# A head's output rows leave PSUM through ScalarE and a buffer, and VectorE adds the buffer in the next head

**Profile.** How to read it: one execution, slowest core, us unless ns; L and a number is a source line. 1 busy time by engine, 2 the same in 40 slices (tenths; PEclk the granted TensorE clock), 3 DMA queues, 4 the chain that set the end, 5 groups by cost and what they waited for, 6 DMA issues and landing times. The chain is left out here.

```text
span 1177.1 us, 33134 instructions
## 1 busy us (share of the span) xinstructions
PE 1043.9 (89%) x13096; PEld 752.7 (64%) x13096; DVE 825.4 (70%) x1330; ACT 514.1 (44%) x978; POOL 285.2 (24%) x191
## 2 busy tenths in 40 slices
PE   5638989898989999998989898989898986799997
PEld 5317676767676767676767667676767675544445
DVE  5798586777768595959595958585858583657672
ACT  1124636454554545354636463636363633142320
POOL 3004141423323132414150504141414140000000
PEclk9968999999999999999999998989898989599999
DMA  3046241405141413232233313142423200035551
GB/s 127 1 165 199 103 122 52 139 29 132 41 131 49 116 58 107 70 97 75 92 88 77 100 65 112 53 113 52 112 53 126 85 0 6 13 135 189 185 191 36
DMA packets 45047, 108.83 MB, mean 92 GB/s; under 512 B 7104, under 2 KB 20928, under 8 KB 45024
## 3 DMA queue, kind: packets, MB, share of 16 engines
q1 hardware_dynamic: 45024, 108.52, 30.2%
HBM read 103.13 MB, written 5.37 MB: 92 GB/s over the span
## 5 line engine op out<-in xcount | busy, mean ns | idle before, releaser
L353 POOL TENSOR_TENSOR KQ<-dec,Q 128x512 f32<-128x512 f32 x128 | 196.8, 1548 | 616.7 <-ACT Q L408 451.6
L602 DVE TENSOR_TENSOR KQ<-dec,K 128x1024 f32<-128x1024 f32 x128 | 180.3, 1409 | 0.0
L790 PE MATMUL pX<-hT,wh 128*128 128x512 f32 x256 | 125.9, 616 | 16.5 <-DVE K L576 14.2
L872 PE MATMUL pM<-X,A 64*64 64x64 f32 x3072 | 120.7, 232 | 21.7 <-ACT X L464 13.3
L872 PEld LDWEIGHTS pM<-X,A 64*64 64x64 f32 x3072 | 109.7, 146 | 33.3 <-issue 33.3
L576 DVE SCALAR_TENSOR_TENSOR K<-pX,cw,K 128x1020 f32<-128x1020 f32 (+2 forms) x48 | 61.2, 1274 | 95.2 <-ACT K L404 94.5
L464 ACT COPY X<-pM 128x256 f32<-128x256 f32 x192 | 69.9, 373 | 129.7 <-PE pM L892 122.5
L839 PE MATMUL pX<-KQ 128*64 128x64 f32 x3072 | 114.7, 233 | 1.4 <-POOL KQ L353 0.9
L649 DVE STREAM_TRANSPOSE XT<-X 128x256 f32<-128x256 f32 x160 | 70.1, 443 | 56.7 <-ACT X L464 55.4
L839 PEld LDWEIGHTS pX<-KQ 128*64 128x64 f32 x3072 | 104.2, 146 | 6.6 <-DVE KQ L602 1.1
L892 PE MATMUL pM<-M,XT 64*64 64x64 f32 x2560 | 91.8, 221 | 0.0
(11 more groups left out here) (215 smaller groups left out, 1771.5 us busy)
## 6 DMA issues: line engine op xcount, KB each, us to landing
dec<-decay_dram SPq DMA_DIRECT2D x128, 512.0 KB
cwb<-route_dram SPq DMA_DIRECT2D x32, 512.0 KB, 3.8
wh<-Wh_dram SPq DMA_DIRECT2D x16, 512.0 KB, 3.3
decay_dram<-dec SPq DMA_DIRECT2D x8, 512.0 KB, 7.0
w<-w_dram SPq DMA_DIRECT2D x64, 64.0 KB, 1.9
wo<-Wo_dram SPq DMA_DIRECT2D x16, 128.0 KB, 2.0
dec<-wmod_dram SPq DMA_DIRECT2D x1, 1536.0 KB, 6.6
x<-x_dram SPq DMA_DIRECT2D x1, 1024.0 KB, 9.1
```

The costliest lines, as they stand in the source:

```text
L353: pool.tensor_tensor(later(KQ[:, lv % 2, 1, :], s), later(dec[:, lv, :], s), later(Q[:, :], s), ALU.mult).then_inc(s_qscaled, 1)
L602: dve.tensor_tensor(KQ[:, lv % 2, 0, :], dec[:, lv, :], K[:, :], ALU.mult).then_inc(s_scaled, 1)
L790: last = pe.matmul(ps[:, t0:t1], wh[:, k, c, :], hT[:, c, t0:t1], start=c == 0, stop=c == DC - 1)
L872: last = pe.matmul(pFirst[g][r, c], A[r, lv, n, :], X[r, n, :], start=True, stop=True)
```

**Timings so far.**

- Time, median of 3 runs: 1182.06 us (1173.97 to 1183.23)
- The profiled execution: 1178.88 us, span 1177.1 us
- TensorE (PE) busy: 1043.9 us, 89%
- VectorE (DVE) busy: 825.4 us, 70%
- ScalarE (ACT) busy: 514.1 us, 44%
- GpSimd (POOL) busy: 285.2 us, 24%
- Mean granted TensorE clock: 0.951 of full speed

**Reference program.**

```python
y = o * jax.nn.silu(gate)
y = y * jax.lax.rsqrt(jnp.mean(y * y, -1, keepdims=True) + EPS) * norm_w
return y.reshape(B, T, H * DV) @ Wo        # a sum over the 16 heads
...
h = _layernorm(x, axis=-1) * (1 + ca) + sa
x = x + ga * _L0_attn_ref(h, ...)
h = _layernorm(x, axis=-1) * (1 + cb) + sb
x = x + gb * _L0_ffn_ref(h, ...)
```

**Change tried.**

`add_head` is taken out of VectorE's program. ScalarE gets `take_rows` at the end of its part of a head: eight copies out of `pM`, each multiplied by its column of `fr`, into a new buffer `rowsb` in SBUF (8 blocks of 256 columns); the semaphore `s_acc` now comes from these. VectorE adds the whole buffer to `attn` in one operation, `add_rows`, in the next head, behind `turn_across`; head 0 adds zeros, and one more call behind the loop adds the rows of the last head. ScalarE waits on `s_added` before it overwrites the buffer.

```diff
+            rowsb = hb("rowsb", [P, NB, D])
...
-            s_acc = hsem("s_acc", 2)
+            s_acc, s_added = hsem("s_acc", 2), hsem("s_added", 1)
...
-                    for t in (A, AqD, AqX, XC):
+                    for t in (A, AqD, AqX, XC, rowsb):
                         last = pool.memset(t, 0.0)
...
+                    def take_rows(h, k):
+
+                        act.wait_ge(s_ow, nth(s_ow, h, k + 1))
+                        if k == 0:
+                            act.wait_ge(s_ms, nth(s_ms, h, 5))
+                            act.wait_ge(s_added, nth(s_added, h, 1))
+                        for n in range(4 * k, 4 * k + 4):
+                            last = act.mul(rowsb[:, n, :], pM[:, n * D:(n + 1) * D], fr[:, n:n + 1])
+                        last.then_inc(s_acc, 1)
...
                             gate(h + 1)
                             silu(h + 1, 2, V[:, :])
+                        take_rows(h, 0)
+                        take_rows(h, 1)
...
-                    def add_head(h, k):
-
-                        dve.wait_ge(s_ow, nth(s_ow, h, k + 1))
-                        for m in range(4):
-                            n = 4 * k + m
-                            ps = pM[:, n * D:(n + 1) * D]
-                            last = dve.scalar_tensor_tensor(attn[:, n, :], ps, fr[:, n:n + 1], attn[:, n, :],
-                                                            ALU.mult, ALU.add)
-                        last.then_inc(s_acc, 1)
+                    def add_rows(h):
+
+                        dve.wait_ge(s_acc, nth(s_acc, h, 2))
+                        dve.tensor_tensor(attn[:, :, :], attn[:, :, :], rowsb[:, :, :], ALU.add).then_inc(s_added, 1)
...
                         turn_across(h)
+                        add_rows(h)
                         if following:
                             fir(n, 0, K, pX, 1)
...
                         dve.wait_ge(s_ms, nth(s_ms, h, 5))
-                        add_head(h, 0)
-                        add_head(h, 1)
                         if following:
                             own_key(n)
 
                     all_heads(dve, front, body)
+                    add_rows(H)
```

**Estimate beforehand.** The prediction took VectorE as the limit between heads: fifteen junctions at 2.2 us give 33 us, less 2.3 us for the last addition and 0.3 us for slower copies, net 30 us, from 1182 to 1152 us, range 1139 to 1164.

**Outcome.** The kernel now needs 4.1% less time.

The median went from 1181.26 us to 1130.11 us (4 runs each). The ratio is 0.9587, with a 95% interval from 0.9526 to 0.9648. The profiled execution took 1129.83 us (span 1128.0 us).

What follows compares the result with a forecast made beforehand.

Steps and rivals of the forecast that it cites:

- What bounds the junction: Between heads, VectorE is the limit: 3.23 us of multiply-adds precede the own keys, for which TensorE waits 2.3 us.
- 2.2 us a junction, 33 us in all: At each of fifteen junctions: gain between 2.3 and 3.2 us, less a first scaling of 2.05 instead of 1.26 us.
- The copies off the path: At the junction, ScalarE's eight scaled copies take 3.4 to 3.7 us, end near 550.7, and should not bind TensorE.
- the 1 us each at which they were to bind: Slower case at the junction: copies end near 555, second products start late by about 0.5 us; 1196 us, slower 0.02.
- The addition in VectorE's idle stretch: In the next head, VectorE's addition over 2048 columns costs 2.29 us, inside 6.22 us of idling before the next K.
- The end after the last head: Behind the last head, the addition has nothing to hide behind: 2.3 us, plus 0.3 us for slower copies.
- net 30 us: Whole kernel: fifteen junctions give 33 us, less 2.3 and 0.3 us after the last head; 1182 becomes 1152 us.

**Why the prediction was right in its mechanism and too small in its size.**

The main cause of the gain, 49.1 us between the two profiled executions where 30 us were forecast: VectorE no longer spends 3.2 us between one head and the next, while TensorE waits for the copies that come after. That shortens a period (from one head to the same point of the next) at full clock from 55.81 to 53.69 us, 31.8 us over fifteen junctions. A second cause adds 16.9 us, and the forecast had no term for it: TensorE's pause of 2.3 us had let its granted clock fall to half in ten of the fifteen junctions, and without the pause it doesn't fall.

- **What bounds the junction** was named rightly: VectorE's time ahead of its copies for the next head, the own keys (`own_key`) first. With eight multiply-adds that nobody reads put in their way, and ScalarE still taking the rows, the changed kernel took 1219.55 us instead of 1130.11 us; that is more than the change had gained, because they held VectorE for 5.26 us and not for 3.23 us. With `own_key` merely moved ahead of the additions in the kernel before, it took 1171.15 us, the same as before (1175.62 us) within its interval, since VectorE's copies behind the own keys came as late as ever: TensorE's wait only moved there, and was 2.7 us long.
- **2.2 us a junction, 33 us in all**, from VectorE's 3.23 us less what its first scaling of K loses beside GpSimd's, held: 2.12 and 31.8 us. Both halves of the estimate are in the trace. VectorE gives up 3.23 us, and the first scaling grows from 1.26 to 2.20 us, 0.94 us; the forecast had 2.05 us for it. The difference is 2.3 us, of which 2.12 us arrive; TensorE's waits at the junction went from 2.73 to 0.69 us. The Trainium skill, page "SBUF — State Buffer", section "SBUF: two separate sides", says that a VectorE operation with two SBUF inputs and a GpSimd operation that reads SBUF lock each other out of one pair of ports; the scaling is of that kind, and its 2.20 us beside GpSimd's operations agree with that, against 1.21 us where GpSimd stood still (at 567.90 us in the trace of the kernel before).
- **The copies off the path**, ScalarE's eight, held: 3.02 us, less than the 3.4 to 3.7 us forecast and far from the 1 us each at which they were to bind. TensorE's first products into `pM` started without a wait, and its second 2.5 us after the last copy.
- **The addition in VectorE's idle stretch** held: 2.29 us, and the idle stretch shrank from 6.22 to 3.90 us.
- **The end after the last head** was forecast to cost 2.6 us and cost 3.2 us: the addition 2.29 us as forecast, and 0.95 us where slower copies were to cost 0.3 us. It came back: the rest of the program, experts included, took 4.2 us less. 3.7 us of that lie ahead of the first expert's product (43.10 us before, 39.37 us after, from the first operation behind the heads), in two groups of products with equal operands, 6.88 and 6.25 us before, 4.00 and 5.38 us after. They start at half clock in the kernel before (0.50 from 1011 to 1018 us), and in the changed kernel the clock is back sooner (0.74 in the like 7 us); why sooner, no run tested.
- **The step that failed** is "net 30 us": the sum was made from one junction at full clock and multiplied by fifteen, as if the kernel before ran all its heads like that. It had no term for the clock, which was worth 16.9 us. Ten of the fifteen periods were longer than that one by 1.0 to 2.2 us. With TensorE kept busy in its pause by two products that nobody reads, and nothing else changed, all periods of the kernel before became 55.8 us and its median went from 1175.62 to 1162.80 us. In the profiled executions the fifteen periods gave 17.4 us and the span 12.4 us, mainly because the clock fell in the last head instead (20.65 us there became 24.94 us, at a granted clock of 0.73 instead of 1.00). The kernel before varies from 1170.69 to 1184.68 us, and its 13 runs go roughly with their mean granted clock, 0.963 in the shortest and 0.949 in the longest; how many junctions lost it in each isn't known, since only single executions were profiled.
- The sign stood on the page before: a mean clock of 0.951, and in its row of 40 slices, which gives the granted clock in tenths, 8 and 9 in turn in the late heads. A table of periods with their clocks would have turned them into microseconds.

```profile
PEclk9968999999999999999999998989898989599999
```

Why the clock fell in ten junctions and not in the other five, behind pauses as long (2.28 to 2.29 us in the five that kept it, 2.28 to 2.30 us in the ten that lost it), stays open.

**What to carry to other kernels.**

When a change removes a wait of TensorE inside a loop, list every iteration with its length and granted clock first: the removed wait is worth its time on the path, and also what the products behind it lose at half clock. To price the second part by itself, fill the wait with products that nobody reads. The filling can move the loss: here 4.3 us of it came back in the last head, so read the stretches behind the loop too. And a wait is worth what the engine behind it can deliver sooner: moving one operation ahead of another on a full engine only moved the wait.

**What the runs showed of the hardware.**

A pause of TensorE of 2.3 us was enough to bring the granted clock to 0.50 in ten of fifteen junctions, and each loss cost 1.0 to 2.2 us; a pause of 0.37 us in the filled kernel cost none. After pauses of 4.3 us the clock fell in all fifteen. Eight multiply-adds of 128x256 took VectorE 3.23 us with one operand in PSUM and 5.26 us with both tensors in SBUF, beside GpSimd's scaling in both cases; of the second kind a single one lasted up to 1.555 us, where the median was 0.479 us.
